# Turning gathered tokens in pairs instead of fours, with the last low parts moved to VectorE

**Trace summary.** How to read it: one execution, slowest core, us unless ns; L and a number is a source line. 1 busy time by engine, 2 the same in 40 slices (tenths; PEclk the granted TensorE clock), 3 DMA queues, 4 the chain that set the end, 5 groups by cost and what they waited for, 6 DMA issues and landing times.

```text
span 387.0 us, 5446 instructions
## 1 busy us (share of the span) xinstructions
PE 329.5 (85%) x1703; PEld 233.2 (60%) x1703; DVE 243.1 (63%) x602; ACT 178.9 (46%) x438; POOL 168.4 (44%) x168
## 2 busy tenths in 40 slices
PE   6999898899999767664999990278999888999995
PEld 2553255577777632253888850266877765877773
DVE  3567676557667898413587830575766798666652
ACT  1443435866777553012445420136761555665452
POOL 9600003994000070488762017740351254896653
PEclk9999989999999957658899996578999999999999
DMA  7000014030000800011347144200000400000000
GB/s 225 1 2 1 1 38 166 0 124 0 3 1 29 325 30 0 21 41 27 77 82 76 50 111 161 54 0 0 2 1 3 163 2 0 0 3 0 1 29 27
DMA packets 10587, 18.14 MB, mean 47 GB/s; under 512 B 1232, under 2 KB 6224, under 8 KB 10432
## 3 DMA queue, kind: packets, MB, share of 16 engines
q1 hardware_dynamic: 9056, 14.71, 11.3%
q0 software_dynamic: 1504, 3.08, 4.8%
HBM read 14.71 MB, written 3.08 MB: 46 GB/s over the span
## 4 chain that ended last, share of the span: by engine, by line
PE 60%; DVE 19%; POOL 7%; ACT 5%; issue 4%; DMA 3%; POOLq 0%; SPq 0%; DVEq 0%; ACTq 0%
PE ps L554 5%; PE ps L843 4%; PE ps L832 4%; PE ps L527 3%; PE ps L653 3%; PE ps L544 3%; PE ps L655 3%; PE ps L654 3%; POOL area_s L1409 3%; PE ps L778 2%; PE ps L754 2%; POOL w L1341 2%; POOL area L1418 2%; PE ps L756 2%; PE ps L755 2%
## 5 line engine op out<-in xcount | busy, mean ns | idle before, releaser
L1375 POOL TENSOR_TENSOR hid_lo<-area_s,hid_hi 128x512 fp32r<-128x512 f32 x32 | 41.4, 1294 | 28.0 <-ACT hid_hi L1175 28.0
L1341 POOL TENSOR_TENSOR w<-w_raw,w 128x768 fp32r<-128x768 f32 x16 | 29.0, 1819 | 46.8 <-ACT w L1036 46.1
L365 PE MATMUL ps<-warm,ones_bf 128*128 128x512 bf16 x134 | 42.0, 467 | 1.5 <-POOL warm L1299 1.5
L1409 POOL DMA_INDIRECT area_s<-x_rows,rows_i x31 | 29.6, 956 | 26.2 <-DVE rows_i L1842 14.9
L1958 DVE TENSOR_TENSOR area_s<-ps,area_s 128x512 f32<-128x512 f32 x32 | 22.1, 690 | 20.4 <-ACT area_s L1168 18.8
L653 PE MATMUL ps<-x_hi,w_hi 128*128 128x512 f32 x64 | 28.5, 445 | 3.4 <-DVE area_s L1963 3.4
L1168 ACT ACTIVATE area_s<-ps 128x512 f32<-128x512 f32 x32 | 19.1, 597 | 22.7 <-PE ps L655 22.6
L1654 DVE TENSOR_REDUCE m<-ps 128x2 f32<-128x512 f32 x24 | 16.6, 692 | 18.2 <-PE ps L527 18.1
L365 PEld LDWEIGHTS ps<-warm,ones_bf 128*128 128x128 bf16 x134 | 14.9, 118 | 20.7 <-issue 12.1
L1142 ACT ACTIVATE area_s<-ps 128x256 f32<-128x256 f32 x31 | 11.9, 385 | 33.3 <-PE ps L756 33.1
L1418 POOL DMA_INDIRECT area<-y_rows,slot_i x16 | 15.1, 946 | 27.5 <-DMA y_rows<-area_s 23.0
(11 more groups left out here) (319 smaller groups left out, 860.7 us busy)
## 6 DMA issues: line engine op xcount, KB each, us to landing
w_raw<-experts_in SPq DMA_DIRECT2D x4, 1536.0 KB, 6.6
w_raw<-experts_in SPq DMA_DIRECT2D x1, 1920.0 KB, 7.4
y_rows<-area_s SPq DMA_DIRECT2D x15, 128.0 KB, 2.1
pack<-pack_in SPq DMA_DIRECT2D x1, 1370.5 KB, 8.6
w_raw<-experts_in SPq DMA_DIRECT2D x1, 1152.0 KB, 5.4
x<-x_in SPq DMA_DIRECT2D x2, 256.0 KB, 3.0
x_rows<-xh SPq DMA_DIRECT2D x2, 256.0 KB, 2.0
out<-x SPq DMA_DIRECT2D x2, 256.0 KB, 3.0
```

What stands on the lines that cost most here:

```text
L365: mm(ps[:, bank, :], ones_bf[:, :], warm[:, :], start=True, stop=True)
L1341: g.tensor_tensor(w2_rest[:, e, cols], w2_words[:, e, cols], w2_first[:, e, cols].bitcast(F32), ALU.subtract)\
L1375: g.tensor_tensor(hid_lo[:, u, :], hid3[:, u, :], hid_hi[:, u, :].bitcast(F32), ALU.subtract).then_inc(s["hid_split"], 1)
L1409: g.indirect_dma_start(out=xg[:, j % GATHERS, :], out_offset=None, in_=x_rows, in_offset=bass.IndirectOffsetOnAxis(ap=rows_i[:, j:j + 1], ...
```

**Starting point.**

| what | value |
|---|---|
| median time | 388.96 us |
| profiled execution, its span | 389.09 us, 387.0 us |
| TensorE, VectorE, ScalarE, GpSimd busy in the span | 85%, 63%, 46%, 44% |
| indirect gather of a tile, GpSimd (L1409) | 31 times, 956 ns; one every 1.25 us, landed 2.9 us after its issue (median; 2.4 to 4.9) |
| low part of an expert's weights, GpSimd (L1341) | 16 times, 1819 ns |
| ScalarE, 128x256 from PSUM (L1142) | 385 ns |
| VectorE, 128x256 from PSUM (L1910) | 422 ns |
| first gather issued; tile 0's products; last tile's products | 159.51 us; 168.65 us; 222.03 us |

**Reference program.**

```python
def step(acc, ew):
    wg, wu, wd, ce = ew
    hid = jax.nn.silu(x @ wg) * (x @ wu)
    y = hid @ wd
    return (acc + ce[:, None] * y, None)
# x: 1024 tokens x 128; 16 experts, F = 256; ce is zero but for each token's 2 best experts
```

**Patch.** The first tile is turned and split alone, then the second, then the rest in pairs. A pair is turned after the products of the tile just before it. The gathers count on five semaphores in turn. The low parts of experts 12 to 15 are made by VectorE ahead of its first tile, no longer by GpSimd between the gathers. The filler before the first tile grows from 10 products to 22. The rest of the diff only lets later stages share semaphores with earlier ones (their waits get an offset); it is left out here.

```diff
@@ -59,7 +59,8 @@
 PAIRS_ALL = 2 * TOK
 TILES = PAIRS_ALL // P + E2 - 1
 ROUNDS = (TILES + 1) // 2
-GROUPS4 = (TILES + 3) // 4
+TURNS = [(0, 1), (1, 2)] + [(j, min(j + 2, TILES)) for j in range(2, TILES, 2)]
+TURN_OF = [n for n, (first, end) in enumerate(TURNS) for _ in range(first, end)]
 GATHERS = 8
 OUT_PARTS = (range(0, 4), range(4, NT - 1), range(NT - 1, NT))
 FIRST_PACK = "sm_w"
...
@@ -112,10 +117,11 @@
         s.update({n: s[earlier] for n, (earlier, _) in LATER.items()})
         x_loaded = [ctx.enter_context(nc.semaphore(f"x_loaded{h}")) for h in range(2)]
         w2_in = [ctx.enter_context(nc.semaphore(f"w2_in{k}")) for k in range(4)]
-        xg_in = [ctx.enter_context(nc.semaphore(f"xg_in{k}")) for k in range(2)]
-        gathered = [16 * len([j for j in range(TILES) if j // 4 % 2 == k]) for k in range(2)]
+        xg_in = [ctx.enter_context(nc.semaphore(f"xg_in{k}")) for k in range(5)]
+        gathered = lambda n: 16 * sum(end - first for first, end in TURNS[n % 5:n + 1:5])
         y_stored = [*x_loaded, s["pack_a_in"], s["pack_b_in"]]
-        w3_in, yg_in = w2_in[0:2], xg_in
+        w3_in = w2_in[0:2]
+        yg_in = [ctx.enter_context(nc.semaphore(f"yg_in{k}")) for k in range(2)]
         x_rows = nc.dram_tensor("x_rows", (TOK, C), F32, kind="Internal").ap()
         y_rows = nc.dram_tensor("y_rows", (TILES * P, C), F32, kind="Internal").ap()
         ps = ctx.enter_context(nc.psum_tensor("ps", [P, 8, BANK], F32))
...
@@ -731,23 +737,24 @@
                         m = mm(ps[:, 3, 0:32], places[:, k * NT + t, :], begun[:, k * NT + t, :],
                                start=(hf == 0 and k == 0 and t == 0), stop=(k == 1 and t == NT - 1))
             m.then_inc(s["rows_mm"], 1)
-            keep_clock(10, 4)
+            keep_clock(22, 4)
 
             def turn_gathered(g):
                 if g >= 1:
                     pe.wait_ge(s["xg_split"], DONE["xg_split"] + g)
-                n = min(4, TILES - 4 * g)
-                pe.wait_ge(xg_in[g % 2], 16 * (4 * (g // 2) + n))
-                for j in range(4 * g, 4 * g + n):
-                    m = tr(ps[:, 5, tile(j % 4)], xg[:, j % GATHERS, :], ident)
+                pe.wait_ge(xg_in[g % 5], gathered(g))
+                for j in range(*TURNS[g]):
+                    m = tr(ps[:, 5, tile(j % 2)], xg[:, j % GATHERS, :], ident)
                 m.then_inc(s["xg_T"], 1)
 
             off = {}
 
             def gate_up2(j):
                 off[j] = pe.value_load(offsets[0:1, j:j + 1], min_val=0, max_val=(E2 - 1) * EW)
-                pe.wait_ge(s["xg_split"], DONE["xg_split"] + j // 4 + 1)
-                pe.wait_ge(s["w2_split"], min(j, E2 - 1) + 1)
+                pe.wait_ge(s["xg_split"], DONE["xg_split"] + TURN_OF[j] + 1)
+                pe.wait_ge(s["w2_split"], min(j, 11) + 1)
+                if j >= 12:
+                    pe.wait_ge(s["w2_split_v"], min(j, E2 - 1) - 11)
                 if j >= 3:
                     pe.wait_ge(s["hidden"], DONE["hidden"] + j - 2)
                 y, cols = ps[:, 2 + j % 3, :], slice(j % 8 * P, (j % 8 + 1) * P)
...
@@ -785,12 +792,14 @@
             pe.wait_ge(s["offsets_ready"], DONE["offsets_ready"] + 1)
             for j in range(TILES):
                 gate_up2(j)
+                if j == 0:
+                    turn_gathered(1)
                 if j >= 2:
                     turn_hidden(j - 2)
                 if j % 2 and j >= 5:
                     down2((j - 5) // 2)
-                if j % 4 == 1 and j // 4 + 1 < GROUPS4:
-                    turn_gathered(j // 4 + 1)
+                if j % 2 and j + 1 < TILES:
+                    turn_gathered(TURN_OF[j + 1])
             turn_hidden(TILES - 2)
             down2(ROUNDS - 3)
             turn_hidden(TILES - 1)
...
@@ -1129,11 +1138,12 @@
                 high_weights(e)
 
             def high_gathered(g):
-                n = min(4, TILES - 4 * g) * P
+                first, end = TURNS[g]
                 act.wait_ge(s["xg_T"], DONE["xg_T"] + g + 1)
-                if g >= 2:
-                    act.wait_ge(s["gu_mm"], DONE["gu_mm"] + 4 * (g - 1))
-                a(x_hi[:, g % 2 * BANK:g % 2 * BANK + n], ps[:, 5, 0:n], ACT.Copy).then_inc(s["xg_high"], 1)
+                if end > 8:
+                    act.wait_ge(s["gu_mm"], DONE["gu_mm"] + end - 8)
+                a(x_hi[:, first % 8 * P:(first % 8 + end - first) * P], ps[:, 5, first % 2 * P:(first % 2 + end - first) * P],
+                  ACT.Copy).then_inc(s["xg_high"], 1)
 
             def swish2(j):
                 act.wait_ge(s["gu_mm"], DONE["gu_mm"] + j + 1)
...
@@ -1153,8 +1163,10 @@
                 swish2(j)
                 if j % 2 and j >= 3:
                     high_hidden((j - 3) // 2)
-                if j % 4 == 2 and j // 4 + 1 < GROUPS4:
-                    high_gathered(j // 4 + 1)
+                if j == 0:
+                    high_gathered(1)
+                if j % 2 and j + 1 < TILES:
+                    high_gathered(TURN_OF[j + 1])
             high_hidden(ROUNDS - 2)
             high_hidden(ROUNDS - 1)
             nc.scalar.preload_act_table_set("natural_log_exp_and_others")
...
@@ -1405,12 +1417,10 @@
             pool.wait_ge(s["rows_ready"], DONE["rows_ready"] + 1)
             for j in range(TILES):
                 if j >= GATHERS:
-                    pool.wait_ge(s["xg_T"], DONE["xg_T"] + (j - GATHERS) // 4 + 1)
+                    pool.wait_ge(s["xg_T"], DONE["xg_T"] + TURN_OF[j - GATHERS] + 1)
                 g.indirect_dma_start(out=xg[:, j % GATHERS, :], out_offset=None, in_=x_rows,
                                      in_offset=bass.IndirectOffsetOnAxis(ap=rows_i[:, j:j + 1], axis=0))\
-                    .then_inc(xg_in[j // 4 % 2], 16)
-                if j in (7, 8, 9, 10):
-                    late_low_weights(12 + j - 7)
+                    .then_inc(xg_in[TURN_OF[j] % 5], 16)
             for k in range(4):
                 pool.wait_ge(y_stored[k], 16 + 16 * (ROUNDS // 4))
             for t in range(NT):
...
@@ -1896,11 +1906,16 @@
             experts_of_tiles()
             link(second_half[5]())
 
+            for e in range(12, E2):
+                dve.wait_ge(s["w2_high"], DONE["w2_high"] + e - 7)
+                v.tensor_tensor(w2_rest[:, e, :], w2_words[:, e, :], w2_first[:, e, :].bitcast(F32), ALU.subtract)\
+                    .then_inc(s["w2_split_v"], 1)
+
             def low_gathered(g):
-                n = min(4, TILES - 4 * g) * P
+                first, end = TURNS[g]
                 dve.wait_ge(s["xg_high"], DONE["xg_high"] + g + 1)
-                cols = slice(g % 2 * BANK, g % 2 * BANK + n)
-                v.tensor_tensor(x_lo[:, cols], ps[:, 5, 0:n], x_hi[:, cols].bitcast(F32), ALU.subtract)\
+                cols = slice(first % 8 * P, (first % 8 + end - first) * P)
+                v.tensor_tensor(x_lo[:, cols], ps[:, 5, first % 2 * P:(first % 2 + end - first) * P], x_hi[:, cols].bitcast(F32), ALU.subtract)\
                     .then_inc(s["xg_split"], 1)
 
             def multiply2(j):
...
@@ -1930,8 +1945,10 @@
                 multiply2(j)
                 if j % 2 and j >= 3:
                     low_hidden((j - 3) // 2)
-                if j % 4 == 2 and j // 4 + 1 < GROUPS4:
-                    low_gathered(j // 4 + 1)
+                if j == 0:
+                    low_gathered(1)
+                if j % 2 and j + 1 < TILES:
+                    low_gathered(TURN_OF[j + 1])
                 if j % 2 == 0 and j >= 6:
                     results_out((j - 6) // 2)
             low_hidden(ROUNDS - 2)
...
@@ -1941,7 +1958,7 @@
             results_out(ROUNDS - 1)
 
             def combine2(hf):
-                dve.wait_ge(yg_in[hf], gathered[hf] + 8 * 16)
+                dve.wait_ge(yg_in[hf], 8 * 16)
                 for t in range(4 * hf, 4 * hf + 4):
                     link(v.scalar_tensor_tensor(t2[:, t, :], yg[:, 0, t, :], rs[:, 7, t:t + 1], t1[:, t, :], ALU.mult, ALU.add))
                     last = v.scalar_tensor_tensor(t2[:, t, :], yg[:, 1, t, :], rs[:, 8, t:t + 1], t2[:, t, :], ALU.mult, ALU.add)
```

More of the change, by code:

```diff
@@ L88 @@
 xh_stored
-w2_split
-w_high w_split x_high x_split ce_T ceT_ready weight gate up silu scaled hid hid_high hid_split down t2_ready
+w2_split w2_split_v
+w_high w_split x_high x_split ce_T ceT_ready weight gate up silu hid hid_high hid_split down t2_ready
 bq4_ready pick_ready
-k3_mm q3_mm v3_mm v3_ready q3_exp_in q3_exp k3_neg k3_exp k3_ready kcum q3_divisor q3_ln q3_factor q3_ready q3T q3T_ready k3T k3T_ready ctx ctx_ready
-q3a_ready q3b_ready v3exp_ready s3 s3_masked o3T o3T_ready proj3 tbo_ready t3_ready fin_ready""".split()
+k3_mm q3_mm v3_mm v3_ready k3_ready q3_factor q3_ready q3T q3T_ready k3T k3T_ready
+q3a_ready q3b_ready v3exp_ready s3_masked o3T o3T_ready tbo_ready fin_ready""".split()
 LATER = {
@@ L101 @@
     "xg_high": ("hT_ready", 2), "gated": ("attn_T_ready", 4), "hh_ready": ("expd", 8), "out_stored": ("xh_stored", 32),
[3 rows of a table added]
```

(37 more changed lines are left out.)

**Predicted.** TensorE was taken to bound the sixteen-expert stage, standing still for each pair's turn, copy and subtraction. 389.0 us before, plus 4.4 for tile 30 starting late, plus 0.5 for the clock, gave 394 us, range 387.5 to 402.

**After the run.** The kernel now needs 3.0% more time.

The kernel after has a median of 402.66 us, the kernel before 389.92 us over all its runs by then: a ratio of 1.030 with a 95% interval of 1.025 to 1.036, slower by about 12 us. The profiled execution took 401.94 us with a span of 400.1 us (before 389.09 and 387.0). Some executions of most kernels here, before and after alike, took over 420 us with a lower clock; the ratios and all times from here on leave those out, and without them the medians are 401.94 us after and 388.96 us before.

The account below looks back on a forecast made before the run.

Parts of the forecast that it names:

- The gathers hold back the kernel before, and the change frees them: Sixteen-expert stage: tile 6 waits for gathers of tiles 8 to 11, delayed by four GpSimd subtractions of 1.82 us, then removed.
- Each pair adds a round trip to TensorE's path, 1.05 us: Sixteen-expert stage: turn, copy and subtraction stop TensorE 1.1 us per pair; eleven pairs from tile 8 lose 11.5 us.
- Tile 8 starts 7 us earlier, since the first pairs lead up more cheaply: Tile 8 of the sixteen-expert stage starts at about 181.5, 7 us earlier, pairs 2-3 and 4-5 costing less than 4.1 us.
- The clock should hold; half a microsecond allowed: New pair loop, about 74% busy, keeps the full clock; 0.5 us allowed on average for a fall in the first pairs.
- VectorE's subtractions delay nothing: Start of the sixteen-expert stage: VectorE's four subtractions, about 1 us each, are done by 165 and delay nothing.
- What follows is unchanged: After tile 30 of the sixteen-expert stage, the rest of the kernel takes the same time as before.

**Why the prediction was right about the direction, and short on the size.**

The main cause, shown: every pair of tiles is turned (transposed) directly ahead of its own products, so TensorE stands still while ScalarE copies and VectorE subtracts. A pair takes 4.50 us instead of 3.04, and the 11 pairs from tile 8 to tile 30 lose 16.1 us (49.53 against 33.41). With the same pairs turned one tile earlier the kernel took 381.56 us instead of 401.94, a pair 3.19 us, and TensorE was 98% busy instead of 78%. With batches of four turned directly ahead of their use, and nothing else changed in the kernel before, its time went from between 387.84 and 390.98 us to 396 us.

The forecast was 394 us, 5 us slower than before. The median is 401.94 us (402.66 over all executions), 12 to 13 us slower, at the very top of the range of 387.5 to 402. A change within 2% had been given a chance of 0.67 and a slowdown of over 2% only 0.28; it was the latter. The direction and the mechanism were right, and the forecast slowdown was less than half of the measured one. Point by point:

- *The gathers hold back the kernel before, and the change frees them.* Right. With the low parts on VectorE, more fillers and the old batches of four the kernel took 385.16 us.
- *Each pair adds a round trip to TensorE's path, 1.05 us.* The mechanism was right and the size too small: 1.46 us. (The forecast says 1.1 us first and then multiplies 1.05 by eleven.) Copy, subtraction and three waits from the turn's end are what TensorE's own idle shows, 1.01 us. But the weight loader idles 1.25 us, because the turn itself must also run out before ScalarE can read it: its weights are loaded by 220.03 us and its products end at 220.27. In the kernel before the next weights load meanwhile. And the forecast left out what a stop does afterwards: 0.30 us before the odd tile, for the read of its weight offset into a register. With both offsets of a pair read before the stop, this gap vanished, a pair took 4.18 us, and the kernel 398.88 us. The two omissions, 0.24 and 0.30 us, less 0.09 us of such gaps in the kernel before and 0.04 us by which 1.05 was above 1.01, make 0.41 us a pair, or 4.6 us for eleven pairs: 16.1 us lost instead of 11.5.
- *Tile 8 starts 7 us earlier, since the first pairs lead up more cheaply.* This step failed: it started 3.5 us earlier. The start of the stage was not at fault. The 22 fillers took 6.31 us, less than the forecast's 7.7, and tile 0 started at 165.74, ahead of the forecast's 166.5 (here the forecast was not tight: in the kernel with pairs turned one tile earlier the same fillers took 7.69 us). But from tile 0 to tile 8 the forecast has 15.0 us and the trace 19.34. TensorE's products stopped for 0.78, 1.10, 1.01 and 1.40 us ahead of tiles 0, 1, 2 and 4, so the first tiles were no cheaper than the later ones. With the low parts back on GpSimd and the clock full, the same way took 17.26 us, still 2.3 us over the forecast; the other 2.1 us go with the clock.
- *The clock should hold; half a microsecond allowed.* It did from 175 us on, at 78% busy. It did not in the first pairs: 0.50 between 170 and 175. I put the term at about 2 us in such an execution, an estimate from the one comparison just given; that other run differs in more than the clock. The ground for the forecast was thin too. It was one stretch of the kernel before, 175 to 180, with 3.04 us of work at full clock, and the next stretch has the clock already down:

```profile
180.00:185.00 5.00, 1.82 (x6) 1.54 (x7) 0.00 (x0) 0.00 (x0) 3.93 (x5) 0.57 0.17 35
```

- *VectorE's subtractions delay nothing.* Right for TensorE and VectorE (3.56 us, done by 164.7). They made two issues of gathers longer, by 0.5 us each, which nothing waited for.
- *What follows is unchanged.* Right: from tile 30 to the end 165.5 us against 165.0.

The profiled executions add up: 0.83 us late into the stage, then 3.54 + 0.83 = 4.4 won up to tile 8, 16.1 lost to tile 30, 0.5 after it: 0.8 - 4.4 + 16.1 + 0.5 = 13.0, against 400.1 - 387.0 = 13.1 us of span.

Where the intended gain went: freeing the gathers brings nothing once TensorE needs 2.25 us per tile against 1.25 us for a gather. With the low parts put back between the gathers the paired kernel took 399.95 us, no more than with them moved, though with a better clock in its first pairs; GpSimd waited 20.4 us for TensorE in the changed kernel.

The Trainium skill, "TensorE: Matmul & The Clock Gate", section "Single matmul latency", says that a single bf16 matmul at full clock takes a fixed time of some 0.17 us on top of its columns. The trace agrees in kind, though the turns are fp32: the loader idles 0.24 us longer than TensorE's own idle (1.25 against 1.01) around each stop, and only 1.0 us in all between tiles 8 and 30 of the kernel before.

**What to carry to other kernels.**

On an engine that runs its program in order, place a producer at least one unit of work ahead of its consumer: one tile of lead was worth 20 us here, of which some 2 us may be the clock. Finer batches shorten each round trip but make it come more often, so they pay only where the round trip is covered. And count a stop on the engine's front end, from the last weights loaded to the next, with the register reads that the full stream had hidden, not from the end of one matmul to the start of the next.

**What the runs showed of the hardware that I had not expected.**

- A register read that hardly shows in a full stream (0.09 us a pair in the kernel before) costs 0.30 us after a stop. The rows of the kernel after, by their source line, for the read and the arithmetic on what it read: duration ns min/median/max, first and last start.

```profile
L753 PEldq TENSOR_LOAD <-offsets x31: 297/301/498, 163.1 to 232.6; - x31
L753 PEldq FUSED_REGOPS  x31: 151/151/165, 163.7 to 232.9; - x31
```

- The issue of a gather on GpSimd took 1.47 and 1.43 us while VectorE subtracted one SBUF operand from another, and 0.94 us right after. With those subtractions away from VectorE the same two issues took 0.95 us each:

```profile
161.53 0.95 POOL L1419 DMA_INDIRECT area_s<-x_rows,rows_i  x1 [0.30 <-issue]
162.78 0.95 POOL L1419 DMA_INDIRECT area_s<-x_rows,rows_i  x1 [0.30 <-issue]
```

  The Trainium skill, "SBUF — State Buffer", section "Who interferes with whom", says that a VectorE `tensor_tensor` with both inputs in SBUF contends with GpSimd's reads; these rows agree, with about half a microsecond per issue, here without effect on the first tile.
- The clock fell at about 168.2 in the changed kernel, with 2.88 us of work in the 5 from 165 and no idle of TensorE longer than 1.10 us since the fillers. With the low parts back on GpSimd it held through 3.04 and then 2.41 us of work in 5, with stops of 0.84, 1.10, 1.13 and 1.66 us. Neither the busy share of such a stretch nor the longest stop told which; what decides was not tried.
